# The q, k, v product of an attention layer in three one-pass products instead of one four-byte product

## The chip, the cores and the metric

One core of a Trainium2 chip. The time is the device time of one execution in microseconds (us). Before the change it is 586.07 us, the median of three runs (583.39 to 586.58).

## What is computed

Two feed-forward layers with a routed mixture of 16 experts stand around one attention layer, over 4096 tokens of width 128 in float32. The change is in the attention's first product. Cut to what matters:

```
x = x + 0.5 * ffn(layernorm(x))
# attention, on 16 sequences of 256 tokens, 16 heads of 8
h = layernorm(x)
q, k, v = split(h @ w_qkv.T)            # 128 -> 3 * 128, the product that changes
q', k' = exp(q @ rf.T / 8 - |q|), exp(k @ rf.T / 8 - |k|)    # 64 features a head
kv = sum over n of k' v ;  norm = q' . sum over n of k'
x = x + (q' kv / (norm + 1e-6)) @ w_out.T + b_out
x = x + 0.5 * ffn(layernorm(x))
```

## The kernel before

All of x lies in SBUF. The program has three stages: the first feed-forward (8 chunks of 512 tokens, each in 9 blocks j of experts), the attention (16 rows `a` of 256 tokens: one sequence a row), the second feed-forward. Each engine has its own instruction list, written out by hand and run in order; semaphores tie them. TensorE's matmuls are of two kinds. The feed-forward splits each operand into a high part of type F32R and a low part (the rest), and `three_passes` adds high by high, high by low and low by high, each a matmul of one pass over its columns. The q, k, v product, the transposes of x and some others use plain F32 operands; the profile shows such a 384-column matmul as two records.

**The attention's pipeline.** A row of the attention works on four rows at once. For the sequence `a+2` it does the layer norm (statistics by VectorE as `stats` and `meanvar`, `rstd` by GpSimd, `xn` by VectorE), the transpose of `xn` by TensorE into the PSUM bank T2 (which is the bank pY), the copy of the transposed tile into `x_t` by ScalarE (`x_t_copy`), and at the end of TensorE's row `qkv_product(a+2)`: two matmuls, one for each half t of 128 tokens, into the PSUM banks T0 and T1. Those banks hold, just before, the transposed stacks of the sequence `a+1`; ScalarE copies T0 away (`qk_r`, counted by `qk_even_ready`) and VectorE copies T1 away (`qk_r`, counted by `qk_odd_ready`). So half 0 waits for ScalarE's copy, half 1 for VectorE's:

```
def qkv_product(a):
    pe.wait_ge(xta_ready, a + 1)
    for t, bank in enumerate((T0, T1)):
        ...
            pe.wait_ge((qk_even_ready, qk_odd_ready)[t], 2 * a)
```

Behind the product in TensorE's list stands the next row: `o_product` (L1382), two feature units (L1338), and `transpose_o`, which waits for ScalarE's copy `o_sb`. When both halves are in PSUM, ScalarE copies and squares q and k (`stack`, `squares`, L624), and VectorE makes the low part of the stack (L1000), the squared norms (L1015) and `v_ones`.

VectorE's list at the end of a row is: `add_projection(a-1)` (L1051, adds the attention's result to X), `att_stats(a+3)` (L746 and L751), `kv_mask(a)` (`kv_own`, L1058), `stack_copy(a+1, 1)` (`qk_r` out of T1, L1028). In row 13, the last with a product, the statistics are those of the second feed-forward: four tiles in place of two.

Rows 0 to 13 do the products 2 to 15. Products 0 and 1 are made earlier: product 0 in the last chunk of the first feed-forward (chunk 7), behind block j = 3 of its 9 blocks, product 1 behind that chunk. In the same chunk VectorE has at j = 3, behind its two operations of the block (`weighted`, L896, and `gated`, L909), one on the random features (`rf_r`, L960); ScalarE has at j = 2 the copies `rf_r` and `ident_r`; GpSimd takes the low part `gated_lo` of each block (L428) and then the layer norm's `rstd` for sequence 1.

Of the kernel before, what the change touches and what calls it, by code (L numbers as in the profile page):

```python
# [30 lines left out]
P = 128  # L31
# [55 lines left out]
def macaron_kernel(nc, x, wall, gate_k, gate_b, wqkv, wout, b_out, rft, pair_sel, norm_sel, out):  # L87
# [3 lines left out]
    with ExitStack() as ctx:  # L91
# [61 lines left out]
        bout_rows = sb("bout_rows", [P, H])  # L153
        rf_raw = sb("rf_raw", [STACK, HG * NF])
        rf_r = sb("rf_r", [STACK, HG * NF], F32R)
        x_t = sb("x_t", [P, BT])
        squares = sb("squares", [P, 2, 2 * H])
        n2 = sb("n2", [P, 2 * 2 * HEADS])
        norm2_least = sb("norm2_least", [P, 1])
# [82 lines left out]
        ffn_x_done = sem("ffn_x_done")  # L242

        xta_ready = sem("xta_ready")
        qkv_ready = sem("qkv_ready")
        stack_hi_ready = sem("stack_hi_ready")
        squares_ready = sem("squares_ready")
# [122 lines left out]
        def _(pool):  # L370
# [53 lines left out]
            def ffn(f0, ln0):  # L424
                def lo_part(n, j):

                    pool.wait_ge(gated_hi_done, n + 1)
                    nc.gpsimd.tensor_tensor(gated_lo[:, j % 3], gated[:, j % 3], gated_hi[:, j % 3].bitcast(F32),  # L428
                                            ALU.subtract).then_inc(gated_lo_done, 1)

                def chunk(c, prev, nxt2):
                    n0 = (c + f0) * BLOCKS
                    for j in range(BLOCKS):
                        if j == (0 if prev else 1) and nxt2:
                            rstd_of(c + (2 + ln0), TILES)
                            shift_of(c + (2 + ln0), TILES, c + shift0(f0))
                        if j >= 1:
                            lo_part(n0 + (j - 1), j - 1)
                        elif prev:
                            lo_part(n0 - 1, BLOCKS - 1)  # L440
                        if before_attention(c, f0):
                            if j == 1:
                                rstd_of(LN_ATT, 2)
                            if j == 3:
                                rstd_of(LN_ATT + 1, 2)
                            if j == 6:
                                stack_dup(0)

                chunk(0, False, True)
                with pool.Fori(1, CHUNKS - 2) as c:  # L450
                    chunk(c, True, True)
                chunk(CHUNKS - 2, True, False)
                chunk(CHUNKS - 1, True, False)
                lo_part((f0 + CHUNKS) * BLOCKS - 1, BLOCKS - 1)
# [37 lines left out]
        def _(act):  # L492
# [49 lines left out]
            def ffn(f0, ln0):  # L542
# [12 lines left out]
                def chunk(c, prev, nxt, nxt2):  # L555
                    f = c + f0
                    n0, m0 = f * BLOCKS, f * PAIRS
                    for j in range(BLOCKS):
# [6 lines left out]
                        if before_attention(c, f0):  # L565
                            if j == 2:
                                act.wait_ge(rf_loaded, 16 * 13)
                                copy(rf_r[:], rf_raw[:]).then_inc(rf_ready, 1)
                                copy(ident_r[:], ident[:]).then_inc(ident_r_ready, 1)
                            if j == 3:  # L570
                                x_t_copy(0, T1)
                            if j == 4:
                                qk_hi(0, 0)
                            if j == 5:
                                qk_hi(0, 1)
                            if j == 6:
                                x_t_copy(1, T1)
# [156 lines left out]
        def _(dve):  # L734
# [142 lines left out]
            def ffn(f0, ln0):  # L877
# [6 lines left out]
                def chunk(c, prev, nxt, nxt2):  # L884
# [5 lines left out]
                    for j in range(BLOCKS):  # L890
# [58 lines left out]
                        if before_attention(c, f0):  # L949
# [6 lines left out]
                            if j == 3:  # L956
# [2 lines left out]
                                dve.wait_ge(rf_ready, 1)  # L959
                                tt(rf_r[64:96, :], rf_raw[64:96, :], rf_r[64:96, :].bitcast(F32),  # L960
                                   ALU.subtract).then_inc(rf_ready, 1)
                            if j == 4:
                                ln_apply(LN_ATT + 1, BT, 2)
                            if j == 4:
# [2 lines left out]
                            if j == 5:  # L967
                                qk_lo(0, 1)
                                v_copy(0, 1, 0)
                            if j == 7:  # L970
                                squared_norms(0)
                                att_stats(2)
# [24 lines left out]
            def qk_lo(a, t):  # L997
                bank = qkv_bank(t)
                dve.wait_ge(squares_ready, 2 * a + (t + 1))
                tt(qk_stack[:, t, :, 32:64], bank[:, 0:2 * H].rearrange("p (g d) -> p g d", g=2 * QG),  # L1000
                   qk_stack[:, t, :, 0:32].bitcast(F32), ALU.subtract).then_inc(stack_lo_ready, 1)

            def v_copy(a, t, p):
                dve.wait_ge(squares_ready, 2 * a + (t + 1))
# [56 lines left out]
            def row(a, p):  # L1061
# [18 lines left out]
                    ln_apply(a + (2 + LN_ATT), (a + 2) * BT, 2)  # L1080
                if has(a, -1):
                    add_projection(a - 1)
                if has(a, 3):
                    att_stats(a + 3)
                elif a == ROWS - 3:
# [48 lines left out]
        def _(pe):  # L1134
# [36 lines left out]
            def ffn(f0, ln0):  # L1171
# [13 lines left out]
                def chunk(c, prev, nxt, nxt2):  # L1185
# [4 lines left out]
                    for j in range(BLOCKS):  # L1190
# [62 lines left out]
                        if before_attention(c, f0):  # L1253
# [3 lines left out]
                                transpose_x(LN_ATT, T1, 2)  # L1257
                            if j == 3:

                                pe.wait_ge(small_loaded, 16 * 4)  # L1260
                                qkv_product(0)
                            if j == 4:

# [23 lines left out]
                pe.wait_ge(silu_done, (f0 + CHUNKS) * BLOCKS + SILU_CREDIT)  # L1287
                if f0 == 0:

                    pe.wait_ge(xta_ready, 2)  # L1290
                    pe.wait_ge(ident_r_ready, 1)
                    transpose_k_stack(0)

# [4 lines left out]
                    transpose_y(f0 + CHUNKS - 1)  # L1298

            def qkv_product(a):  # L1300
                pe.wait_ge(xta_ready, a + 1)
                for t, bank in enumerate((T0, T1)):
                    if not isinstance(a, int) or a > 0:

                        pe.wait_ge((qk_even_ready, qk_odd_ready)[t], 2 * a)
                    nc.tensor.matmul(bank[:, 0:3 * H], x_t[:, t * P:(t + 1) * P], wqkv_sb[:], start=True,  # L1306
                                     stop=True).then_inc(qkv_ready, 1)

            def transpose_stack(a, s, bank):

# [105 lines left out]
            def row(a, p):  # L1416
# [21 lines left out]
                    kv_product(a, 1, p)  # L1438
                if has(a, 2):
                    if has(a, 1):  # L1440
                        pe.wait_ge(xta_ready, a + 2)
                    transpose_x(a + (2 + LN_ATT), T2, 2)
                if has(a, 0):

# [100 lines left out]
```

## Time and profile before

| | |
|---|---|
| median of three runs | 586.07 us (583.39 to 586.58) |
| the profiled execution | 587.58 us, of which the span of the trace is 585.8 us |
| TensorE (PE) busy | 530.6 us, 91% of the span |
| VectorE (DVE), ScalarE (ACT), GpSimd (POOL) busy | 414.0, 404.4 and 253.5 us |
| first feed-forward, attention, second feed-forward | to about 229 us, to about 390 us, to the end |
| mean granted clock of TensorE | 0.975 of full speed |

All times are microseconds from the span's start, unless marked ns. PE is the matmul part of TensorE, PEld its weight loads, which can run under an earlier matmul. A record of a matmul ends later than the next one starts, since matmuls are pipelined: what a matmul costs is the distance from its start to the next one's start. The same holds, to a smaller extent, for VectorE and ScalarE. Text in brackets at a row's end is the idle time of the engine just ahead of it, and what ended it.

### The profile page before, as it was taken

Reading aid. Unit: us, or ns where it says so; the run is one execution under the profiler, and the core shown is the slowest. Engines: PE = TensorE matmul, PEld = TensorE weight load, DVE = VectorE, ACT = ScalarE, POOL = GpSimd, SP = SyncE. Lnnn points to the kernel's source line nnn. Section 1 sums busy time; section 2 is a strip of 40 time slices with the busy share of each in tenths; the row PEclk is TensorE's granted clock in tenths of the full one; section 3 lists DMA queues with packets and bytes.
Section 4 is the critical chain, followed back from the end, with each engine's and each line's share of the span. In section 5 each row is a group of like instructions: output and inputs, shape, how many; then the busy total and the mean of one; then the engine's idle time right before and its main releaser. Section 6 shows DMA issues by size and latency. Waiting matters only on the chain.

```text
span 585.8 us, 11872 instructions
## 1 busy us (share of the span) xinstructions
PE 530.6 (91%) x3280; PEld 404.4 (69%) x3280; DVE 414.0 (71%) x1251; ACT 404.4 (69%) x821; POOL 253.5 (43%) x287
## 2 busy tenths in 40 slices
PE   1399999999999786999999999959999999999996
PEld 0277777777778564767676767636777777777884
DVE  2787887887967743566666666557797887886853
ACT  3558777786675535788888888846678668776553
POOL 2355475564655532121222222113556465465554
PEclk9999999999999979899999999977999999999999
DMA  6310000000000000000000000000000000000001
GB/s 194 99 35 1 2 0 0 0 0 0 1 0 2 1 0 1 1 2 1 0 0 0 0 0 2 3 0 2 1 20 1 18 0 18 18 0 18 20 0 36
DMA packets 5934, 7.22 MB, mean 12 GB/s; under 512 B 904, under 2 KB 5392, under 8 KB 5904
## 3 DMA queue, kind: packets, MB, share of 16 engines
q1 hardware_dynamic: 5472, 5.10, 2.9%
q10 hardware_dynamic: 432, 1.77, 0.9%
q8 instruction: 13, 0.21, 0.2%
q14 instruction: 17, 0.14, 0.1%
HBM read 4.77 MB, written 2.10 MB: 12 GB/s over the span
## 4 chain that ended last, share of the span: by engine, by line
PE 49%; ACT 7%; DVE 4%; issue 3%; ACTq 0%; POOL 0%; POOLq 0%; DVEq 0%
PE T L1313 4%; PE T L1306 4%; PE pU L1361 3%; PE pG L1347 3%; PE pU L1382 3%; PE pU L1143 3%; PE pG L1143 2%; PE pC L1238 2%; PE pU L1145 2%; PE pU L1144 2%; PE pG L1145 2%; PE pG L1144 2%; PE pY L1143 2%; PE pY L1144 2%; PE pY L1145 2%
## 5 line engine op out<-in xcount | busy, mean ns | idle before, releaser
L428 POOL TENSOR_TENSOR gated_lo<-gated,gated_hi 128x512 fp32r<-128x512 f32 x144 | 185.6, 1293 | 146.7 <-ACT gated_hi L500 146.7
L582 ACT ACTIVATE silu_g<-pG 128x512 f32<-128x512 f32 x128 | 76.4, 597 | 88.0 <-PE pG L1145 85.7
L896 DVE TENSOR_TENSOR weighted<-pC,silu_g 128x512 f32<-128x512 f32 x128 | 88.3, 690 | 66.5 <-ACT silu_g L582 33.3
L500 ACT ACTIVATE gated_hi<-gated 128x512 fp32r<-128x512 f32 x144 | 90.0, 625 | 12.4 <-DVE gated L909 12.2
L909 DVE TENSOR_TENSOR gated<-pU,weighted 128x512 f32<-128x512 f32 x128 | 88.5, 691 | 6.8 <-DVE weighted L896 3.1
L1143 PE MATMUL pU<-x_hi,w_hi 128*128 (+1 forms) x144 | 59.2, 411 | 3.1 <-DVE gated L909 3.1
L1143 PE MATMUL pY<-gated_hi,w_hi 128*128 128x512 f32 x144 | 56.9, 395 | 2.0 <-POOL gated_lo L428 2.0
L1145 PE MATMUL pU<-x_hi,w_lo 128*128 (+1 forms) x144 | 57.7, 401 | 0.0
L1144 PE MATMUL pU<-x_lo,w_hi 128*128 (+1 forms) x144 | 57.6, 400 | 0.0
L1143 PE MATMUL pG<-x_hi,w_hi 128*128 (+1 forms) x128 | 57.3, 448 | 0.0
L1145 PE MATMUL pY<-gated_hi,w_lo 128*128 128x512 f32 x144 | 56.4, 392 | 0.0
L1144 PE MATMUL pY<-gated_lo,w_hi 128*128 128x512 f32 x144 | 56.4, 391 | 0.0
L1238 PE MATMUL pC<-combine_t,sel_r 128*128 128x512 f32 x128 | 51.8, 405 | 2.4 <-ACT combine_t L500 2.4
L1144 PE MATMUL pG<-x_lo,w_hi 128*128 (+1 forms) x128 | 51.7, 404 | 0.0
L1145 PE MATMUL pG<-x_hi,w_lo 128*128 (+1 forms) x128 | 51.5, 403 | 0.0
L467 POOL TENSOR_TENSOR X<-X,bout_rows 128x256 f32 (+1 forms) x16 | 11.7, 730 | 81.4 <-DVE X L1051 81.4
L651 ACT ACTIVATE silu_g<-pG 128x512 f32<-128x512 f32 x64 | 38.5, 603 | 8.4 <-PE pG L1347 7.5
L644 ACT ACTIVATE exp_k<-pG 128x512 f32<-128x512 f32 x64 | 35.0, 609 | 2.9 <-PE pG L1338 2.9
L1143 PEld LDWEIGHTS pU<-x_hi,w_hi 128*128 128x128 f32 x144 | 27.9, 193 | 11.3 <-DVE gated L909 5.4
L1143 PEld LDWEIGHTS pY<-gated_hi,w_hi 128*128 128x128 f32 x144 | 27.3, 190 | 9.6 <-POOL gated_lo L428 3.7
L1313 PE MATMUL T<-ident_r,stack 128*104 128x128 f32 x256 | 30.3, 262 | 3.1 <-DVE stack L1024 2.2
L1145 PEld LDWEIGHTS pU<-x_hi,w_lo 128*128 128x128 f32 x144 | 27.9, 194 | 6.3
(152 smaller groups left out, 1087.0 us busy)
## 6 DMA issues: line engine op xcount, KB each, us to landing
X<-x_dram SPq DMA_DIRECT2D x8, 256.0 KB, 2.8
out_dram<-X SPq DMA_DIRECT2D x8, 256.0 KB, 2.1
exp_k<-wall_dram ACTq DMA_DIRECT2D x1, 576.0 KB, 5.4
silu_g<-wall_dram ACTq DMA_DIRECT2D x1, 576.0 KB, 7.3
gated<-wall_dram ACTq DMA_DIRECT2D x1, 576.0 KB, 10.5
sel_raw<-pair_sel_dram SPq DMA_DIRECT2D x4, 128.0 KB, 8.2
wqkv_sb<-wqkv_dram SPq DMA_DIRECT2D x1, 192.0 KB, 2.8
rf_raw<-rft_dram SPq DMA_DIRECT2D x12, 2.0 KB
```

The costliest lines, as they stand in the source:

```text
L428: nc.gpsimd.tensor_tensor(gated_lo[:, j % 3], gated[:, j % 3], gated_hi[:, j % 3].bitcast(F32), ALU.subtract).then_inc(gated_lo_done, 1)
L500: return nc.scalar.activation(o, i, ACT.Copy)
L582: nc.scalar.activation(silu_g[:, j % 4], pG[:, j % 2], ACT.Silu).then_inc(silu_done, 1)
L644: nc.scalar.activation(exp_k[:, cols], pG[:, u % 2], ACT.Exp, scale=NF ** -0.5).then_inc(exp_done, 1)
L651: nc.scalar.activation(exp_q[:, u * CT:(u + 1) * CT], pG[:, u % 2], ACT.Exp, scale=NF ** -0.5).then_inc(exp_done, 1)
L896: tt(weighted[:, j % 2], pC[:], silu_g[:, j % 4], ALU.mult).then_inc(s_used, 1)
L909: tt(gated[:, j % 3], up, factor, ALU.mult).then_inc(gated_done, 1)
L1143: nc.tensor.matmul(o, w_h, x_h, start=start, stop=False)
L1144: nc.tensor.matmul(o, w_h, x_l, start=False, stop=False)
L1145: return nc.tensor.matmul(o, w_l, x_h, start=False, stop=stop)
L1238: nc.tensor.matmul(pC[:], sel_r[:, j * P:(j + 1) * P], combine_t[:], start=True, stop=True).then_inc(c_ready, 1)
L1313: last = nc.tensor.matmul(bank[0:STACK, i * BT + t * P:i * BT + (t + 1) * P], stack[:, 2 * QG * t + 2 * s + i, :], ident_r[:], start=True, ...
```

## The change

The product no longer takes `x_t` and `wqkv_sb` as F32. The weights are split once, in chunk 7: ScalarE writes the high part `wqkv_hi` (F32R) at j = 2, GpSimd the low part `wqkv_lo` at j = 3. The transposed x is split for each sequence: ScalarE's copy now writes `x_t` as F32R, which is the high part, and a new operation of VectorE, `x_tl_part`, reads the PSUM bank and `x_t` and writes the rest into `x_tl`. The product of each half is three matmuls of one pass by `three_passes`, and it waits for `xtl_ready`, which `x_tl_part` counts, instead of `xta_ready`. Product 0 also waits for `wqkv_lo_ready`.

```
@@ GpSimd, ffn, chunk 7 @@
                             if j == 3:
+                                pool.wait_ge(wqkv_hi_ready, 1)
+                                nc.gpsimd.tensor_tensor(wqkv_lo[:], wqkv_sb[:], wqkv_hi[:].bitcast(F32),
+                                                        ALU.subtract).then_inc(wqkv_lo_ready, 1)
                                 rstd_of(LN_ATT + 1, 2)
@@ ScalarE, ffn, chunk 7 @@
                                 copy(rf_r[:], rf_raw[:]).then_inc(rf_ready, 1)
+                                act.wait_ge(small_loaded, 16 * 4)
+                                copy(wqkv_hi[:], wqkv_sb[:]).then_inc(wqkv_hi_ready, 1)
                                 copy(ident_r[:], ident[:]).then_inc(ident_r_ready, 1)
@@ VectorE, ffn, chunk 7: behind rf_r at j == 3, and at j == 6 @@
+                            if j == 3:
+                                x_tl_part(0, T1)
...
+                            if j == 6:
+                                x_tl_part(1, T1)
@@ VectorE, new @@
+            def x_tl_part(a, bank=T2):
+                dve.wait_ge(xta_ready, a + 1)
+                if not isinstance(a, int) or a > 0:
+                    dve.wait_ge(qkv_ready, 2 * a)
+                tt(x_tl[:], bank[:, 0:BT], x_t[:].bitcast(F32), ALU.subtract).then_inc(xtl_ready, 1)
@@ VectorE, row(a, p) @@
                 if has(a, -1):
                     add_projection(a - 1)
+                if has(a, 2):
+                    x_tl_part(a + 2)
                 if has(a, 3):
                     att_stats(a + 3)
@@ TensorE @@
                             if j == 3:
-                                pe.wait_ge(small_loaded, 16 * 4)
+                                pe.wait_ge(wqkv_lo_ready, 1)
                                 qkv_product(0)
...
             def qkv_product(a):
-                pe.wait_ge(xta_ready, a + 1)
+                pe.wait_ge(xtl_ready, a + 1)
...
-                    nc.tensor.matmul(bank[:, 0:3 * H], x_t[:, t * P:(t + 1) * P], wqkv_sb[:], start=True,
-                                     stop=True).then_inc(qkv_ready, 1)
+                    tok = slice(t * P, (t + 1) * P)
+                    three_passes(bank[:, 0:3 * H], x_t[:, tok], x_tl[:, tok], wqkv_hi[:],
+                                 wqkv_lo[:]).then_inc(qkv_ready, 1)
```

The first place is VectorE's list at the end of row 13, before the change. `xn` is the layer norm, X the sum with the attention's result, `kv_own` the masked key-value product, `qk_r` the copy out of T1 that half 1 of the product waits for.

```order
L1028 CAST qk_r<-T 104x512
L759 TENSOR_SCALAR xn<-X,meanvar,rstd 128x128 x2
L1051 TENSOR_TENSOR X<-pC,X 128x256
L746 BN_STATS stats<-X 128x6 x4
L751 BN_AGGR meanvar<-stats 128x2 x4
L1058 TENSOR_TENSOR kv_own<-pU,head_mask 128x256
L1028 CAST qk_r<-T 104x512
```

After the change (the line numbers are those of the new file):

```order
L1050 CAST qk_r<-T 104x512
L770 TENSOR_SCALAR xn<-X,meanvar,rstd 128x128 x2
L1073 TENSOR_TENSOR X<-pC,X 128x256
L1023 TENSOR_TENSOR x_tl<-pY,x_t 128x256
L757 BN_STATS stats<-X 128x6 x4
L762 BN_AGGR meanvar<-stats 128x2 x4
L1080 TENSOR_TENSOR kv_own<-pU,head_mask 128x256
L1050 CAST qk_r<-T 104x512
```

`x_tl` now stands behind the sum on X and ahead of the statistics, the mask and the copy out of T1. Rows 0 to 12 have it at the same place, with two statistics in place of four.

The second place is GpSimd's list in chunk 7, before the change, from the `gated_lo` of the preceding blocks through the two layer norms of the attention:

```order
L377 TENSOR_SCALAR vareps<-meanvar 128x2
L380 TENSOR_TENSOR rstd<-vareps,minus_half 128x2
L428 TENSOR_TENSOR gated_lo<-gated,gated_hi 128x512 x2
L377 TENSOR_SCALAR vareps<-meanvar 128x2
L380 TENSOR_TENSOR rstd<-vareps,minus_half 128x2
L428 TENSOR_TENSOR gated_lo<-gated,gated_hi 128x512 x3
```

After the change:

```order
L383 TENSOR_SCALAR vareps<-meanvar 128x2
L386 TENSOR_TENSOR rstd<-vareps,minus_half 128x2
L434 TENSOR_TENSOR gated_lo<-gated,gated_hi 128x512 x2
L452 TENSOR_TENSOR wqkv_lo<-wqkv_sb,wqkv_hi 128x384
L383 TENSOR_SCALAR vareps<-meanvar 128x2
L386 TENSOR_TENSOR rstd<-vareps,minus_half 128x2
L434 TENSOR_TENSOR gated_lo<-gated,gated_hi 128x512 x3
```

The low part of the weights stands behind the second `gated_lo` of the pair (that of block 2, done at j = 3) and ahead of the layer norm for sequence 1. TensorE's list keeps its order: six matmuls of 384 columns stand where two stood.

## Rows read from the trace of the kernel before

**Rows 1.** Windows: busy us of each engine in a stretch, granted clock.

```profile
275.00:285.00 10.00, 9.95 (x103) 7.23 (x101) 6.82 (x23) 8.71 (x22) 2.28 (x4) 1.00 0.00 0
```

**Rows 2.** Chain of waits through row 4, to the next product.

```profile
278.95 1.54 PE T L1306 x4
280.50 1.04 PE pU L1382 x16
```

**Rows 3.** The product's line, all 32 products (64 records of TensorE).

```profile
L1306 PE MATMUL T<-wqkv_sb,x_t x64: 485/486/590, 199.0 to 366.8; 128*128 128x384 f32 x64
...
  DVE qk_r L1028: 4.7, 15
```

**Rows 4.** Timeline, TensorE and its weight loads in row 4, around the product.

```profile
278.94 1.56 PE L1306 MATMUL T<-wqkv_sb,x_t 128*128 128x384 f32 x4
279.50 0.38 PEld L1306 LDWEIGHTS T<-wqkv_sb,x_t 128*128 128x128 f32 x2 [0.27 <-DVE qk_r L1028]
...
280.43 0.85 PE L1382 MATMUL pU<-silu_g,kv_own 128*32 128x256 f32 x12
```

**Rows 5.** Timeline, VectorE in the same stretch of row 4.

```profile
277.32 0.42 DVE L1051 TENSOR_TENSOR X<-pC,X 128x256 f32 x1 [1.32 <-PE pC L1407]
277.66 0.48 DVE L746 BATCH_NORM_STATS2 stats<-X 128x6 f32 x2
...
278.46 0.39 DVE L1058 TENSOR_TENSOR kv_own<-pU,head_mask 128x256 f32<-128x256 f32 x1
278.77 0.68 DVE L1028 CAST qk_r<-T 104x512 fp32r<-104x512 f32 x1
```

**Rows 6.** Timeline, ScalarE in the same stretch.

```profile
277.52 0.39 ACT L500 ACTIVATE x_t<-pY 128x256 f32<-128x256 f32 x1
...
278.26 0.62 ACT L500 ACTIVATE qk_r<-T 104x512 fp32r<-104x512 f32 x1
```

**Rows 7.** Timeline, TensorE: two 512-column one-pass matmuls; two of 256.

```profile
192.19 0.39 PE L1143 MATMUL pG<-x_hi,w_hi 128*128 128x512 f32 x1
...
192.42 0.39 PE L1144 MATMUL pG<-x_lo,w_hi 128*128 128x512 f32 x1
...
281.77 0.40 PE L1338 MATMUL pG<-rf_r,qk_r 104*128 104x256 f32 x2
...
278.68 0.28 PE L1338 MATMUL pG<-rf_r,qk_r 104*128 104x256 f32 x1
```

**Rows 8.** Timeline, TensorE: two records of one product.

```profile
279.69 0.81 PE L1306 MATMUL T<-wqkv_sb,x_t 128*128 128x384 f32 x2
```

**Rows 9.** Timeline, row 13, where VectorE takes statistics of four tiles.

```profile
364.04 0.39 ACT L500 ACTIVATE x_t<-pY 128x256 f32<-128x256 f32 x1
364.06 0.86 DVE L746 BATCH_NORM_STATS2 stats<-X 128x6 f32<-128x128 f32 x4
...
366.42 0.30 PEld L1306 LDWEIGHTS T<-wqkv_sb,x_t 128*128 128x128 f32 x2 [0.61 <-DVE qk_r L1028]
...
367.26 1.07 PE L1382 MATMUL pU<-silu_g,kv_own 128*32 128x256 f32 x16
```

**Rows 10.** Timeline, last chunk of the first feed-forward, around product 0.

```profile
198.80 1.27 POOL L428 TENSOR_TENSOR gated_lo<-gated,gated_hi 128x512 fp32r<-128x512 f32 x1 [2.82 <-ACT gated_hi L500]
199.00 1.45 PE L1306 MATMUL T<-wqkv_sb,x_t 128*128 128x384 f32 x4
...
200.04 0.23 POOL L377 TENSOR_SCALAR vareps<-meanvar 128x2 f32<-128x2 f32 x1
...
200.16 0.42 DVE L960 TENSOR_TENSOR rf_r<-rf_raw,rf_r 32x256 fp32r<-32x256 f32 x1
```

**Rows 11.** Windows (columns as in rows 1): TensorE idle, and just after.

```profile
194.60:199.00 4.40, 2.55 (x13) 2.16 (x13) 3.75 (x9) 2.10 (x4) 1.58 (x3) 1.00 0.00 0
202.80:204.60 1.80, 0.00 (x0) 0.00 (x0) 1.77 (x6) 0.06 (x1) 0.87 (x1) 1.00 0.00 0
205.00:208.00 3.00, 3.00 (x10) 2.46 (x9) 0.00 (x0) 1.01 (x2) 0.00 (x0) 0.50 0.00 0
```

More of the change, by code:

```diff
@@ L155, in macaron_kernel @@
         rf_r = sb("rf_r", [STACK, HG * NF], F32R)
-        x_t = sb("x_t", [P, BT])
+        x_t = sb("x_t", [P, BT], F32R)
+        x_tl = sb("x_tl", [P, BT], F32R)
+        wqkv_hi = sb("wqkv_hi", [P, 3 * H], F32R)
+        wqkv_lo = sb("wqkv_lo", [P, 3 * H], F32R)
         squares = sb("squares", [P, 2, 2 * H])
@@ L244, in macaron_kernel @@
         xta_ready = sem("xta_ready")
+        xtl_ready = sem("xtl_ready")
+        wqkv_hi_ready = sem("wqkv_hi_ready")
+        wqkv_lo_ready = sem("wqkv_lo_ready")
         qkv_ready = sem("qkv_ready")
@@ L1288, in ffn @@
                 if f0 == 0:
-                    pe.wait_ge(xta_ready, 2)
+                    pe.wait_ge(xtl_ready, 2)
                     pe.wait_ge(ident_r_ready, 1)
@@ L1440, in row @@
                     if has(a, 1):
-                        pe.wait_ge(xta_ready, a + 2)
+                        pe.wait_ge(xtl_ready, a + 2)
                     transpose_x(a + (2 + LN_ATT), T2, 2)
```

## The prediction

> **What bounds the kernel now.** I read the page's busy shares first. TensorE is the busiest engine by far, so I looked for the stretch of the attention rows in the view by windows: there it is busy 9.95 of 10 us, at a granted clock of 1.00, with VectorE at 6.8 and ScalarE at 8.7 [rows 1]. The chain of waits runs through the product and straight on into the next row's `o_product` [rows 2], so a shorter product looks like time saved. But the view of the product's line says what starts it: in 15 places its weight load was released last by VectorE's copy `qk_r` out of T1 [rows 3]. The timelines of row 4 show how close that is. Half 0 starts at 278.94, when ScalarE's copy out of T0 has ended (278.26 + 0.62 = 278.88) [rows 4, 6]. VectorE's copy out of T1 ends at 278.77 + 0.68 = 279.45, and the weight load of half 1 starts at 279.50, 0.05 later, after waiting for it [rows 4, 5]. So in an attention row two things end almost together: TensorE's half 0 and VectorE's copy out of T1. The rows repeat every 9.65 us (`o_product` starts at 280.43 in row 4 and at 367.26 in row 13 [rows 4, 9]), with 14 products in them, numbers 2 to 15.
>
> **What the product gives back.** One record of the F32 product costs the distance to the next: two of them last 0.81 and one 0.486, so 0.323 us [rows 3, 8]; a product of one half is two records, 0.645. A one-pass matmul of 512 columns costs 192.42 - 192.19 = 0.227 (0.23 as the rows round it; several in sequence give 0.227), one of 256 columns 0.40 - 0.28 = 0.12 [rows 7]. No row has 384 columns; the middle of the two is 0.173, and three of them are 0.52. The bounds are 0.12 and 0.227 each, but 256 and 512 lie so evenly about 384 that I keep 0.173 and allow 0.01. A half gets 0.126 shorter. The Trainium skill, FP8 and Floating Point Precision, says that a true FP32 matmul is 4 passes, high and low by high and low. The trace agrees with that in size: 4 x 384 columns at 2.4 GHz are 0.64. By passes alone three would cost 0.48 in place of my 0.52, and the sum below would be 0.6 us lower.
>
> **What VectorE's new operation costs in a row.** `x_tl_part` reads a PSUM bank and SBUF, 128x256, like L1051, which lasts 0.42; the next operation starts 277.66 - 277.32 = 0.34 after it [rows 5]. It stands ahead of the statistics, the mask and the copy out of T1, all in order on VectorE. It also waits for `x_t`, which ScalarE ends at 277.52 + 0.39 = 277.91 [rows 6]. Today the statistics start at 277.66, without that wait. So:
> - `x_tl_part` starts at about 277.94 (0.03 later, somewhat less than the 0.05 between VectorE's copy and the weight load) and the statistics at 278.28, 0.62 later than 277.66: 0.28 of waiting and 0.34 of work.
> - Nothing between there and the copy out of T1 is idle, so the copy ends at 279.45 + 0.62 = 280.07, and half 1's weight load starts at 280.12.
> - From that load to `o_product` row 13 gives the price, since there the load came so late that nothing hid it: 367.26 - 366.42 = 0.84 [rows 9]. With one-pass matmuls it is 0.84 - 0.126 = 0.72.
> - `o_product` then starts at 280.84 in place of 280.43 [rows 4]: **+0.41 us a row**. The shorter half 0 gives nothing, because TensorE then stands idle from about 279.57 to 280.12, with `o_product` and the feature units queued behind the product.
>
> What hangs on it moves with it. ScalarE takes half 1 when it is done, squares it, VectorE then takes the squared norms, and all the rest of the row follows TensorE; so the next row starts from the same pattern. Nothing of the 0.41 is taken back within a row: I see no wait there that is fed by an engine which doesn't move.
>
> Row 13 is a trial of this in the trace of before: its statistics take four tiles, and its copy out of T1 comes late enough that half 1 waits 0.61 [rows 9]. With the change its statistics start after `x_t` (364.04 + 0.39 = 364.43), at 364.80 in place of 364.06: 0.74 later, less 0.126, so +0.61. Row 0 has an emptier VectorE and costs 0.36 by the same steps. The rows 1 to 12 cost 12 x 0.41 = 4.9. Together **+5.9 us**. The unknown in it is the distance behind `x_tl_part`: 0.31 (278.77 - 278.46, behind `kv_own`, another one of 256 columns with a PSUM operand) to 0.42 (no overlap), which is -0.4 to +1.1 us over 14 rows.
>
> **What chunk 7 costs.** There product 0 runs at 199.00, and block 4 waits behind it in TensorE's list [rows 10]. It will wait for two new things. On VectorE `x_tl_part(0)` stands behind `rf_r` (200.16): start at 200.50, end 200.92. On GpSimd `wqkv_lo` starts where the layer norm starts now, at 200.04, behind a `gated_lo` of 1.27 us [rows 10]; for 384 of 512 columns I take three quarters, 0.95, so it ends at 201.0 (the upper bound is 1.27, so 201.3; were it free, VectorE's 200.92 would decide). So the product starts at 201.05 in place of 199.00. Its first matmul also waits for its own weight load, 0.11 (the product of row 4 lasts 1.56, which is 0.486 + 3 x 0.323 and 0.11 more [rows 4]), and six passes are 1.04: block 4 begins at 202.2, where now it begins at 199.00 + 4 x 0.323 = 200.29. **+1.9 us** (1.8 to 2.2). ScalarE's `silu` and VectorE's operations of block 4 follow TensorE, so it isn't given back. ScalarE's `wqkv_hi` (about 0.4, between two copies; ScalarE's next instruction waits for TensorE) and `x_tl_part(1)` at j = 6 (VectorE idle for over 1 us there) I cost at nothing; without that cover they would be 0.4 and 0.34. Product 1 waits for nothing new: -0.13.
>
> **The sum.** 5.9 + 1.9 - 0.1 = +7.7 us. The profiled execution took 587.58, so it would be 595.3; that execution is 1.5 above the median of three, so I predict **593.8 us**. With the bounds above and the spread of the three runs, this case's own range is 592 to 596.
>
> **Rivals.**
> 1. *The copy out of T1 isn't late* (not slower). If `x_tl_part` delayed it by less than about 0.1, TensorE would decide: half 0 ends 0.126 earlier and half 1 is 0.126 shorter. Even then today's weight load at 279.50 is the floor: `o_product` at 279.50 + 0.72 = 280.22, so only -0.2 a row, -2.8 in 14. With chunk 7 that is 587.58 - 2.8 + 1.9 - 0.1 = 586.6, or 585.1 at the median: no change that can be measured. For it speaks that VectorE is idle for 1.32 ahead of L1051 [rows 5]; against it, that `x_t` is only there at 277.91, after that idle time. The point from which it decides is the copy's end at about 279.5. Chance 0.09.
> 2. *The same, and chunk 7's stall is hidden too*: 583.0, faster by half a per cent. It needs `wqkv_lo` and `x_tl_part(0)` before 199, though VectorE's `rf_r` is at 200.16. Chance 0.04.
> 3. *TensorE's clock falls once more.* Ahead of 205 TensorE was idle for 1.8 us and more, and then ran at 0.50, 1.2 GHz; an idle stretch of the same length in 194.6 to 199 left it at 1.00 [rows 11]. The new stall of 2 us in chunk 7 comes between those two, and each fall costs 3.0 us of matmuls at half speed, 1.5 us. One or two more give 595.3 to 596.8. The Trainium skill, TensorE: Matmul & The Clock Gate, on how the gate bites in real kernels, says that a matmul burst too short against the waits between bursts starts cold each time. The trace shows that for one of these two stretches. In the rows, where the new idle time is 0.55 at a time, I expect it to stay at 1.00. Chance 0.22.
> 4. *Only chunk 7 is hidden*, the rows pay: 591.9. Chance 0.05.
>
> The forecast itself has 0.60.
>
> **How the numbers follow.** A measurement of this kernel tells half a per cent, 2.9 us, from no change. Slower by over that is everything above 589.0: forecast, rivals 3 and 4, 0.60 + 0.22 + 0.05 = 0.87. Within it rival 1 with 0.09, faster rival 2 with 0.04. The range reaches from a little below rival 4 to the upper end of rival 3: 590.5 to 597.
>
> **What would show it.** In the profile after, the rows should repeat every 10.05 us in place of 9.65; the weight load of half 1 should start 1.2 after half 0's first in place of 0.56, released by VectorE's `qk_r`, TensorE should be busy 9.4 to 9.5 of 10 us, and the products' matmuls should be 0.17 apart. VectorE should start `x_tl` within 0.05 of the end of `x_t`. In chunk 7 TensorE should stand for 2 us with `wqkv_lo` as releaser. I am wrong if VectorE's copy out of T1 still ends about 0.5 after half 0 starts, as now,, or if some later wait of the row shrinks by 0.4.

## The result, and the profile after

| | before | after |
|---|---|---|
| median (lowest to highest) of six runs each | 586.00 us (583.39 to 586.58) | 597.28 us (594.27 to 597.93) |
| the profiled execution, and its span | 587.58, 585.8 us | 597.93, 595.0 us |
| TensorE, VectorE busy | 530.6, 414.0 us | 530.4, 420.7 us |

The ratio is 1.0195 with an interval of 1.0166 to 1.0224, that is 11.4 us slower (9.7 to 13.1). Forecast were 593.8 us and a range of 590.5 to 597.0: slower was right, but the loss was 11 us and not 7.7, and the median lies 0.3 above the range.

The page of the changed kernel, its busy line:

```profile
PE 530.4 (89%) x3312; PEld 408.5 (69%) x3312; DVE 420.7 (71%) x1267; ACT 405.5 (68%) x822; POOL 255.0 (43%) x288
```

TensorE's busy time is almost unchanged in a span 9.2 us longer; what was added is idle time. First the stretch of one row, by windows (us, then busy us of PE, PEld, DVE, ACT and POOL with their instructions, granted clock, DMA):

```profile
285.69:295.77 10.08, 9.54 (x104) 7.20 (x100) 6.80 (x23) 8.42 (x20) 2.29 (x5) 1.00 0.00 0
```

TensorE is busy 9.54 of 10.08 us, where it was 9.95 of 10 [rows 1], at the same clock. Row 4 shows the hole. TensorE's matmuls in the timeline of the changed kernel (start, duration, instruction, idle time before it and its releaser):

```profile
282.68 0.45 PE L1167 MATMUL T<-wqkv_hi,x_t 128*128 128x384 f32 x1
282.96 0.34 PE L1168 MATMUL T<-wqkv_lo,x_t 128*128 128x384 f32 x1
283.14 0.34 PE L1169 MATMUL T<-wqkv_hi,x_tl 128*128 128x384 f32 x1
283.96 0.44 PE L1167 MATMUL T<-wqkv_hi,x_t 128*128 128x384 f32 x1 [0.49 <-DVE qk_r L1050]
284.25 0.34 PE L1168 MATMUL T<-wqkv_lo,x_t 128*128 128x384 f32 x1
284.42 0.34 PE L1169 MATMUL T<-wqkv_hi,x_tl 128*128 128x384 f32 x1
284.69 1.07 PE L1407 MATMUL pU<-silu_g,kv_own 128*32 128x256 f32 x16
```

VectorE in the same stretch, which answers to [rows 5]:

```profile
281.06 0.42 DVE L1073 TENSOR_TENSOR X<-pC,X 128x256 f32 x1 [1.32 <-PE pC L1432]
281.78 0.43 DVE L1023 TENSOR_TENSOR x_tl<-pY,x_t 128x256 fp32r<-128x256 f32 x1 [0.30 <-ACT x_t L509]
282.12 0.48 DVE L757 BATCH_NORM_STATS2 stats<-X 128x6 f32 x2
...
282.92 0.39 DVE L1080 TENSOR_TENSOR kv_own<-pU,head_mask 128x256 f32<-128x256 f32 x1
283.23 0.68 DVE L1050 CAST qk_r<-T 104x512 fp32r<-104x512 f32 x1
```

And ScalarE's copy, which answers to [rows 6]:

```profile
281.26 0.39 ACT L509 ACTIVATE x_t<-pY 128x256 fp32r<-128x256 f32 x1
```

The matmuls of 384 columns stand 0.17 to 0.18 apart, so the product itself is as short as forecast. But half 1 starts 1.28 us after half 0, because VectorE's copy out of T1 ends at 283.91. It is late by what stands ahead of it: `x_t` ends at 281.26 + 0.39 = 281.65, `x_tl` starts 0.13 after that, and the statistics start at 282.12, 1.06 after the sum on X, where without the new operation they start 0.34 after it [rows 5]. The sum per line over the rows (busy us, mean ns, idle time before) shows how much waiting that makes in all:

```profile
L1167 PE MATMUL T<-wqkv_hi,x_t 128*128 128x384 f32 x28 | 12.3, 438 | 7.1 <-DVE qk_r L1050 6.8
```

That is the line for the 28 halves of the 14 products in the rows: 6.8 us of waiting for `qk_r`. Before it was 4.7 us in weight loads, 15 times, over the whole program [rows 3], most of which an earlier matmul still covered. The chain of waits, through the end of row 4 (start, us, what), goes through VectorE where it went straight from the product to `o_product` [rows 2]:

```profile
282.95 0.10 DVE kv_own L1080
283.05 0.17 issue
283.23 0.69 DVE qk_r L1050
283.92 0.04 issue
283.96 0.44 PE T L1167
```

In the last chunk of the first feed-forward, the timelines of GpSimd, VectorE and TensorE, which answer to [rows 10]:

```profile
198.21 1.27 POOL L434 TENSOR_TENSOR gated_lo<-gated,gated_hi 128x512 fp32r<-128x512 f32 x1 [2.82 <-ACT gated_hi L509]
199.43 0.99 POOL L452 TENSOR_TENSOR wqkv_lo<-wqkv_sb,wqkv_hi 128x384 fp32r<-128x384 f32 x1
200.39 0.40 POOL L383 TENSOR_SCALAR vareps<-meanvar 128x2 f32<-128x2 f32 x1
```

```profile
199.56 1.14 DVE L971 TENSOR_TENSOR rf_r<-rf_raw,rf_r 32x256 fp32r<-32x256 f32 x1
200.74 0.42 DVE L1023 TENSOR_TENSOR x_tl<-T,x_t 128x256 fp32r<-128x256 f32 x1
```

```profile
201.31 0.41 PE L1167 MATMUL T<-wqkv_hi,x_t 128*128 128x384 f32 x1 [2.74 <-DVE x_tl L1023]
```

TensorE stands still 2.74 us. The releaser is VectorE's `x_tl`, not GpSimd's `wqkv_lo`, which ended at 200.42, 0.9 us before the product's first matmul. And VectorE's `rf_r` takes 1.14 us where it took 0.42.

**The books.** From VectorE's `weighted` of block 0 to that of block 4, chunk 7 takes 14.75 us in place of 12.00: **+2.75**. From there to VectorE's sum on X in row 14 (that of sequence 13), which stands behind the last product, the shift grows from 2.13 to 8.87: **+6.74** for the rows. From one sum on X to the next, rows 2 to 11 repeat every 10.11 us in place of 9.60, +0.52 each; the rows outside this loop cost +0.25 (row 0), +0.35 (row 1), +0.36 (row 12) and +0.61 (row 13). The remaining +0.3 is in the second feed-forward. Together 9.8; the first 0.6 of the shift is of the other sign and arises at the start-up, so the spans differ by 9.2.

### The profile page after: what moved, and what is told of

It is laid out like the page before. It is cut to its first block, busy times and chain, and to the rows that moved or that the text cites. A ratio compares the mean times of both kernels' runs of the same rounds, so it can differ in the third digit from the quotient of the medians.

```text
span 595.0 us, 11979 instructions
## 1 busy us (share of the span) xinstructions
PE 530.4 (89%) x3312; PEld 408.5 (69%) x3312; DVE 420.7 (71%) x1267; ACT 405.5 (68%) x822; POOL 255.0 (43%) x288
## 4 chain that ended last, share of the span: by engine, by line
PE 41%; DVE 8%; ACT 8%; issue 5%; ACTq 0%; DVEq 0%; POOL 0%; POOLq 0%
PE pU L1386 3%; PE pU L1407 3%; PE T L1338 3%; PE pU L1167 2%; PE pG L1167 2%; PE pC L1262 2%; PE pG L1372 2%; PE pU L1169 2%; PE pU L1168 2%; PE pG L1169 2%; PE pG L1168 2%; PE pY L1167 2%; PE pY L1168 2%; PE pY L1169 2%; DVE qk_r L1050 2%
## 5 line engine op out<-in xcount | busy, mean ns | idle before, releaser
L1167 PEld LDWEIGHTS pU<-x_hi,w_hi 128*128 128x128 f32 x144 | 27.9, 193 | 11.3 <-DVE gated L920 5.4
L469 POOL TENSOR_SCALAR stack<-stack 128x512 fp32r<-128x512 f32 x16 | 9.9, 621 | 54.9 <-ACT stack L509 46.3
```

Source lines behind the costliest of these rows:

```text
L1167: nc.tensor.matmul(o, w_h, x_h, start=start, stop=False)
```

## The experiments

Each stands against the changed kernel as its base, unless said otherwise; ratios are to the kernel before. "13 rows" is the time from the sum on X of sequence 0 (in row 1) to that of sequence 13 (in row 14), 125.15 us before, "blocks 0 to 4" that of chunk 7 (12.00 before), both in the profiled execution. The clock is the mean granted clock over the timed runs of the kernel, and over those of the kernel before beside them.

| kernel | median us | ratio (interval) | 13 rows | blocks 0 to 4 | clock, and before |
|---|---|---|---|---|---|
| the change | 597.28 | 1.0195 (1.0166 to 1.0224) | +6.48 | +2.75 | 0.975 |
| e1 | 594.67 | 1.0153 (1.0108 to 1.0199) | +5.78 | +4.3 | 0.980, 0.977 |
| e2 | 586.79 | 1.0014 (0.9991 to 1.0037) | -3.32 | +4.1 | 0.975, 0.977 |
| e3 | 590.58 | 1.0084 (1.0053 to 1.0115) | +1.62 | +4.3 | 0.978, 0.977 |
| e4 | 586.97 | 1.0029 (1.0014 to 1.0044) | -2.49 | +2.66 | 0.975, 0.977 |
| e5 | 596.02 | 1.0165 (1.0135 to 1.0195) | +6.46 | +5.4 | 0.975, 0.976 |
| e6 | 593.69 | 1.0129 (1.0105 to 1.0153) | +6.51 | +2.1 | 0.974, 0.976 |
| e7 | 583.09 | 0.9964 (0.9942 to 0.9986) | -3.32 | +0.71 | 0.974, 0.976 |
| e8 | 585.37 | 0.9999 (0.9981 to 1.0016) | -0.31 | 0.00 | 0.976, 0.976 |
| e9 | 582.40 | 0.9967 (0.9950 to 0.9985) | -3.35 | +0.02 | 0.974, 0.978 |
| e10 | 593.25 | 1.0149 (1.0123 to 1.0174) | +6.52 | +0.02 | 0.974, 0.978 |
| e11 | 595.44 | 1.0184 (1.0156 to 1.0211) | +6.55 | +4.3 | 0.976, 0.978 |

The figures over 4 for blocks 0 to 4 (and e6's 2.1) hold a fall of the clock inside that stretch; it is spoken of under e11. The row times given below are those of rows 2 to 11.

**e1, the order of two waits.** `x_tl_part` waits for `x_t` first and then for the product before. Here the two are swapped:

```
             def x_tl_part(a, bank=T2):
-                dve.wait_ge(xta_ready, a + 1)
                 if not isinstance(a, int) or a > 0:
                     dve.wait_ge(qkv_ready, 2 * a)
+                dve.wait_ge(xta_ready, a + 1)
```

> The changed kernel with the two waits ahead of the new VectorE operation in the other order: first the one that has long been met (qkv_ready), then the one that comes late (xta_ready). Theory (the order of the waits leaves 0.13 us from the end of x_t to the start of x_tl, where 0.03 was forecast): the distance falls to 0.03 to 0.05, and every attention row of the loop gets 0.08 to 0.10 shorter (10.13 to about 10.04 us), 1.2 us in all, 596.0. Rival (the 0.13 belongs to ScalarE's write of the new type, or to reading PSUM behind ScalarE): the distance stays 0.13 and the time 597.3.

In its timelines ScalarE's `x_t` of a row ends at 289.18 + 0.39 = 289.57, and VectorE:

```profile
289.18 0.39 ACT L509 ACTIVATE x_t<-pY 128x256 fp32r<-128x256 f32 x1
```

```profile
289.61 0.42 DVE L1023 TENSOR_TENSOR x_tl<-pY,x_t 128x256 fp32r<-128x256 f32 x1 [0.20 <-ACT x_t L509]
```

The gap is 0.04 in place of 0.13, and rows 2 to 11 repeat every 10.02 us: +0.42 against before, where the prediction had +0.41. The 13 rows gain 0.7 us and not the 1.2 of the expectation, because the gap was 0.13 in ten rows only. The ratios of e1 and of the change, 1.0153 and 1.0195, overlap by their intervals; it is the rows that tell them apart.

The order in the source is not the cause by itself. In rows 0, 1, 12 and 13 of the changed kernel, which are written out and not in the loop, the late wait stands first too, and `x_tl` starts 0.03 after `x_t`. ScalarE and VectorE in row 13 (372.29 + 0.39 = 372.68):

```profile
372.29 0.39 ACT L509 ACTIVATE x_t<-pY 128x256 fp32r<-128x256 f32 x1
372.71 0.42 DVE L1023 TENSOR_TENSOR x_tl<-pY,x_t 128x256 fp32r<-128x256 f32 x1 [0.31 <-ACT x_t L509]
```

In e1's written-out rows the gap is 0.10, and in e7, which has e1's order too, it is 0.10 in every row (273.35 + 0.39 = 273.74):

```profile
273.35 0.39 ACT L510 ACTIVATE x_t<-pY 128x256 fp32r<-128x256 f32 x1
273.85 0.42 DVE L1023 TENSOR_TENSOR x_tl<-pY,x_t 128x256 fp32r<-128x256 f32 x1 [0.27 <-ACT x_t L510]
```

The records of the traces name what carries the wait for `x_t`, and the gap follows that each time. When `x_tl` carries it itself (the written-out rows of the changed kernel, the loop of e1), the gap is 0.03 to 0.04. When a separate semaphore instruction ahead of it does (21 ns long; e1's written-out rows, all rows of e7 and e9), it is 0.10. When the register operation that works out the other wait's target does (45 ns, at 281.69 in row 4 of the changed kernel; rows 2 to 11 there), it is 0.13.

**e2, the statistics ahead of the sum on X.** They then run in the 1.32 us in which VectorE waits for the projection anyway.

```
+                if has(a, 3):
+                    att_stats(a + 3)
                 if has(a, -1):
                     add_projection(a - 1)
                 if has(a, 2):
                     x_tl_part(a + 2)
-                if has(a, 3):
-                    att_stats(a + 3)
```

(row 13's statistics move with them.)

> The changed kernel with att_stats(a+3) moved ahead of add_projection(a-1) in VectorE's row, into the 1.3 us in which VectorE waits for TensorE; x_tl_part then directly precedes the mask and the copy out of T1. Theory (the cost in the rows is that x_tl_part's wait and work push the copy out of T1): the copy ends 0.6 to 0.7 earlier, half 1 follows half 0 at once, rows of about 9.45 us in place of 10.13, -9 us, 588 in all, that is the rows below those of the kernel before and only chunk 7's cost left. Rival (the cost lies in the product itself or in x_tl being late for half 0): rows stay above 10 us, 597.

VectorE, TensorE's weight load and its matmuls, in the timelines of row 4:

```profile
279.06 0.42 DVE L1023 TENSOR_TENSOR x_tl<-pY,x_t 128x256 fp32r<-128x256 f32 x1 [0.30 <-ACT x_t L509]
279.42 0.43 DVE L1080 TENSOR_TENSOR kv_own<-pU,head_mask 128x256 f32<-128x256 f32 x1
279.76 0.68 DVE L1050 CAST qk_r<-T 104x512 fp32r<-104x512 f32 x1
```

```profile
279.96 0.19 PEld L1167 LDWEIGHTS T<-wqkv_hi,x_t 128*128 128x128 f32 x1 [0.19 <-ACT qk_r L509]
```

```profile
280.42 0.34 PE L1169 MATMUL T<-wqkv_hi,x_tl 128*128 128x384 f32 x1
280.60 0.34 PE L1167 MATMUL T<-wqkv_hi,x_t 128*128 128x384 f32 x1
```

The copy ends at 280.44, half 1 follows half 0 without a hole, and a row takes 9.36 us: 0.75 less than in the changed kernel and 0.24 less than before. The loss of the rows was the late copy, all of it. The gain of 0.24 is about what both shorter halves are worth once they count (2 x 0.126). The change also lets TensorE's transpose of the next `xn` wait for `x_tl` in place of `x_t`, since `x_tl` reads the bank that it overwrites; e2 keeps that wait, so it costs nothing that shows.

**e3, the low part behind the statistics.** VectorE's wait for `x_t` then has cover, its 0.34 of work stays.

```
-                if has(a, 2):
-                    x_tl_part(a + 2)
                 if has(a, 3):
                     att_stats(a + 3)
+                if has(a, 2):
+                    x_tl_part(a + 2)
```

> The changed kernel with x_tl_part one place later, behind the statistics and ahead of the mask. The wait for x_t is then filled by the statistics, the 0.34 of its work stays ahead of the copy out of T1. Theory: of the 0.72 by which the copy out of T1 is late, 0.34 remains, rows of about 9.75 us (9.605 + 0.13), 5 us less than the changed kernel, 592. Rival (only the wait matters, or only the work): rows of 9.4 or of 10.1 us.

```profile
281.15 0.25 DVE L762 BATCH_NORM_AGGREGATE meanvar<-stats 128x2 f32<-128x6 f32 x2 [0.16 <-DVE stats L757]
281.32 0.41 DVE L1023 TENSOR_TENSOR x_tl<-pY,x_t 128x256 fp32r<-128x256 f32 x1
281.65 0.41 DVE L1080 TENSOR_TENSOR kv_own<-pU,head_mask 128x256 f32<-128x256 f32 x1
```

In VectorE's timeline `x_tl` waits for nothing, and the next operation starts 0.33 after it. Rows 9.745, +0.15: the changed kernel's +0.52 is 0.37 of waiting and 0.15 of work that nothing takes up.

**e4, no low part in the rows.** This kernel leaves out the low part of x in products 2 to 15: VectorE doesn't make it, TensorE waits for `x_t` instead, and its third pass reads what product 1 left in `x_tl`. TensorE's wait ahead of the next transpose goes back to `x_t` as well.

```
-                if has(a, 2):
-                    x_tl_part(a + 2)
...
-                pe.wait_ge(xtl_ready, a + 1)
+                if isinstance(a, int) and a < 2:
+                    pe.wait_ge(xtl_ready, a + 1)
+                pe.wait_ge(xta_ready, a + 1)
```

> The changed kernel without x_tl_part in the attention rows: TensorE waits for x_t and still does three passes, the third with what sequence 1 left in x_tl, so the low part of x is left out of the products 2 to 15. It prices the passes alone. Theory: the copy out of T1 ends as in the kernel before, 0.5 after half 0's start, which is the floor for half 1; a row gets 0.2 shorter than before (9.4 in place of 9.605), the whole 597.3 - 14 x 0.7 = 587.5. Rival (one-pass matmuls of 384 columns save nothing here): rows of 9.6 us and 590.

Rows 9.41 us, -0.19 against before: the three passes alone are a gain. Rival 1 of the prediction had put this floor at -0.2.

**e5, the low part of the weights one block earlier.** GpSimd's `wqkv_lo` moves from j = 3 to j = 2, behind the `gated_lo` of that block in its list.

```
-                            if j == 3:
+                            if j == 2:
                                 pool.wait_ge(wqkv_hi_ready, 1)
                                 nc.gpsimd.tensor_tensor(wqkv_lo[:], ...)
+                            if j == 3:
                                 rstd_of(LN_ATT + 1, 2)
```

> The changed kernel with GpSimd's low part of the weights at block 2 of chunk 7 in place of block 3, in GpSimd's idle time. Theory (in the profile after, rf_r on VectorE takes 1.14 us in place of 0.42 because GpSimd's wqkv_lo runs beside it): rf_r is back at 0.42, x_tl(0) starts 0.72 earlier and block 4 of chunk 7 with it, 0.7 us less than the changed kernel. Rival (rf_r is slow because of what stands behind it, the wait of x_tl): it stays at 1.14 and nothing is gained.

`rf_r` is back at 0.42 us, but the neighbour that `wqkv_lo` has now pays. VectorE's layer norm `xn` and GpSimd, in the timelines:

```profile
194.00 2.23 DVE L771 TENSOR_SCALAR xn<-X,meanvar,rstd 128x128 f32<-128x128 f32 x2 [1.07 <-POOL rstd L386]
```

```profile
193.94 1.26 POOL L434 TENSOR_TENSOR gated_lo<-gated,gated_hi 128x512 fp32r<-128x512 f32 x1
195.16 0.99 POOL L452 TENSOR_TENSOR wqkv_lo<-wqkv_sb,wqkv_hi 128x384 fp32r<-128x384 f32 x1
```

`xn` took 1.54 us in the kernel before and in the changed one, and takes 2.23 here, until 0.1 after `wqkv_lo` is done. No gain that can be measured against the changed kernel.

**e6, e5 and `x_tl_part(0)` at j = 2, behind `att_stats(1)`.**

```
                             if j == 2:
                                 att_stats(1)
+                                x_tl_part(0, T1)
...
-                            if j == 3:
-                                x_tl_part(0, T1)
```

> As the one before, and x_tl(0) stands ahead of block 3's two operations on VectorE. Theory: product 0 follows TensorE's block 3 at once, block 4 starts 2.7 us earlier than in the changed kernel, 594.6; and if the stall in chunk 7 also is what puts TensorE's clock down more often than in the kernel before (the runs of the kernel before have a mean granted clock of 0.977, those of the changed kernel 0.972 to 0.975), the clock returns to 0.977 and the time is 592.5 to 593. Rival (the clock falls because of the short idle times in the rows): the clock stays at 0.973 and the time is 594.6.

`xn` is at 2.23 again and the rows are those of the changed kernel. Blocks 0 to 4 lose 2.1 us, with a fall of the clock among them; in e7, with the same chunk 7 and no fall there, they lose 0.71. The clock did not return to 0.977: its mean over six runs is 0.974.

**e7, e1, e2 and e6 together.** The edits of the rows beside those of e6:

```
                 if has(a, 3):
                     att_stats(a + 3)
                 if has(a, -1):
                     add_projection(a - 1)
                 if has(a, 2):
                     x_tl_part(a + 2)
```

> All at once: statistics ahead of add_projection in the rows, the waits in the other order, the weights' low part and x_tl(0) early in chunk 7. Theory: rows of 9.37 us as with the statistics ahead alone (586.8), chunk 7 2.5 to 2.7 shorter, the clock back at 0.977: 582.5 to 584, 2 us below the kernel before (585.2 to 586.0). Rival (the gain of the passes is taken by the clock): 585 to 586.

583.09 us, ratio 0.9964 (0.9942 to 0.9986). It is the first that beats the kernel before, by 0.4%. The time is in the expected range, but the clock, 0.974, is not the expected 0.977, and chunk 7 keeps 0.71.

**e8, the control: the kernel before with its statistics ahead of the sum on X.**

```
+                if has(a, 3):
+                    att_stats(a + 3)
                 if has(a, -1):
                     add_projection(a - 1)
-                if has(a, 3):
-                    att_stats(a + 3)
```

> The kernel before with the statistics ahead of add_projection, the control for that edit. Theory: in the kernel before TensorE decides the row, with 0.08 us between VectorE's copy and its need, so the earlier copy gives nothing in the rows 1 to 12 and 0.3 in row 13: 585.0, same. Rival (the order of VectorE's list was a cost of its own): rows shorter than 9.6 us, and 2 us or more gained.

The rows stay at 9.59 us and the ratio is 0.9999. The new order of the statistics gains nothing by itself, outside row 13 (0.3 us); what the rows of e2, e7 and e9 gain over the kernel before comes from the shorter product.

**e9, e7 with GpSimd's `wqkv_lo` behind VectorE's `xn`.**

```
                                 pool.wait_ge(wqkv_hi_ready, 1)
+                                pool.wait_ge(xn_ready, LN_ATT + 1)
                                 nc.gpsimd.tensor_tensor(wqkv_lo[:], ...)
```

> The version with all edits, and GpSimd's wqkv_lo now also waits until VectorE's layer norm xn of sequence 0 is written. Theory (VectorE's xn took 2.23 us in place of 1.54 because GpSimd's wqkv_lo ran behind gated_lo, both beside it; operations of VectorE that read PSUM aren't slowed): xn is back at 1.54, the stretch of chunk 7 from block 0 to block 4 is 12.0 to 12.1 us in place of 12.7, and the time 0.6 lower, 582.4. Rival (GpSimd's work slows every operation of VectorE that runs beside it): weighted, at 0.68 to 0.69, gets longer and nothing is gained.

VectorE and GpSimd, in the timelines of chunk 7:

```profile
193.38 1.54 DVE L772 TENSOR_SCALAR xn<-X,meanvar,rstd 128x128 f32<-128x128 f32 x2 [1.07 <-POOL rstd L386]
194.84 0.68 DVE L909 TENSOR_TENSOR weighted<-pC,silu_g 128x512 f32<-128x512 f32 x1
```

```profile
195.07 1.02 POOL L453 TENSOR_TENSOR wqkv_lo<-wqkv_sb,wqkv_hi 128x384 fp32r<-128x384 f32 x1 [0.49 <-DVE xn L772]
```

`xn` is back at 1.54, and blocks 0 to 4 take 12.02 us: chunk 7's loss is gone, to the last 0.02. `weighted` and `gated`, which read PSUM, stay at 0.68 and 0.69 with `wqkv_lo` beside them. 582.40 us, ratio 0.9967: this version beats both kernels, by 2.0 us (0.3%) and by about 13.

**e10, only chunk 7 mended: e6 with that wait.**

```
+                                pool.wait_ge(xn_ready, LN_ATT + 1)
```

> The changed kernel with chunk 7 alone mended in the same way (weights' low part late in block 2, x_tl(0) ahead of block 3), rows as changed. Theory: the stall of product 0 (2.75 us between blocks 0 and 4 in the profile after) is gone but for 0.1, while the rows keep their 6.7: 597.3 - 2.65 = 594.6, or a ratio of 1.0130 to 1.0150 to the kernel before. Rival (the rows' idle time also lowers TensorE's clock): a mean clock at or below 0.973 and 595.5 or more.

Blocks 0 to 4 take 12.02, the rows pay +6.52, the ratio is 1.0149. Against e11, which ran beside it, the medians are 2.2 us apart. The mean clock is 0.974 with the stall gone and 0.976 in e11 with the stall, which speaks against the stall as what makes it lower than the 0.978 of the kernel before.

**e11, the changed kernel once more, unchanged,** to have it beside e9 and e10.

> The changed kernel once more, beside many runs of the kernel before, to settle the size of the whole. The two traces account for 2.7 in chunk 7, 6.7 in the rows, 9.5 in all; the medians were 11.3 apart with an interval of 9.7 to 13.1. If the 9.5 is all: a ratio of 1.016 and equal mean clocks. If TensorE's clock adds 1.5 to 2 us: a ratio of 1.019 to 1.020 with a mean clock 0.003 lower than that of the kernel before.

Ratio 1.0184, 10.8 us (9.1 to 12.3): the first result holds. It lies between the two cases of the expectation, with a mean clock 0.0015 below that of the kernel before. Its windows of chunk 7 (TensorE idle, then the next stretch):

```profile
198.00:201.00 3.00, 0.27 (x2) 0.30 (x3) 2.49 (x4) 0.00 (x0) 2.92 (x4) 1.00 0.01 3
201.80:205.00 3.20, 3.20 (x10) 2.53 (x9) 0.00 (x0) 1.90 (x6) 0.32 (x1) 0.50 0.00 0
```

The same of the changed kernel's first profile:

```profile
198.60:201.20 2.60, 0.00 (x0) 0.00 (x0) 2.46 (x4) 0.00 (x0) 2.52 (x4) 1.00 0.01 3
201.30:204.60 3.30, 3.29 (x16) 2.82 (x16) 0.29 (x1) 1.93 (x5) 0.35 (x2) 1.00 0.00 0
207.00:210.00 3.00, 3.00 (x10) 2.52 (x10) 0.00 (x0) 0.81 (x2) 0.00 (x0) 0.50 0.00 0
```

The same program, after the same stall, ran on at 1.00 (2.4 GHz) in one execution and at 0.50 (1.2 GHz) in the other, where that cost 16.26 - 14.75 = 1.5 us in blocks 0 to 4. But the fall is not added to the others; it stands in place of a later one. From block 4 to the first sum on X, in e11 and in the changed kernel's first profile:

```profile
205.26:248.44 43.18, 34.11 (x241) 25.91 (x240) 22.08 (x59) 23.48 (x50) 10.90 (x13) 0.92 0.00 1
204.31:250.64 46.33, 36.77 (x241) 28.10 (x240) 22.09 (x59) 24.15 (x53) 11.48 (x13) 0.85 0.00 1
```

e11 takes 3.15 us less here, at 0.92 in place of 0.85. From block 0 to that sum it takes 59.44 us, the changed kernel's first profile 61.08, the kernel before 58.08 and e8, whose chunk 7 is that of the kernel before, 56.49. So where the falls lie moves this stretch by over 1.5 us with no edit to it.

## Why the prediction went wrong, step by step

- **The mechanism held.** TensorE's half 1 waits for VectorE's copy out of T1, which `x_tl` makes late; half 0's gain is lost in that wait; nothing of it is given back in the row. e2 takes the copy out of the way, and the whole loss of the rows goes. e4 excludes the passes as the cause, and e8 shows that the order of the statistics gives nothing to the kernel before.
- **The passes: right.** 0.17 to 0.18 apart for 0.173, and from half 1's weight load to `o_product` 284.69 - 283.96 = 0.73 for 0.72.
- **VectorE's work: right.** 0.34 from `x_tl` to the statistics; e3 0.33.
- **The start of `x_tl` after `x_t`: mis-sized in ten rows.** The step said "0.03 later, somewhat less than the 0.05 between VectorE's copy and the weight load". Measured is 0.03 in rows 0, 1, 12 and 13, and 0.13 in rows 2 to 11, where a register operation ahead of `x_tl` carries the wait (e1). Rows 1 to 12 cost 5.9 in place of 4.9, row 13 cost 0.61 as forecast, row 0 0.25 in place of 0.36: 6.74 in place of 5.9. In e1, where the gap is 0.04 in the loop, its rows cost +0.42 each, as forecast.
- **Chunk 7: a term missing.** The step let `rf_r` last its old 0.42 us [rows 10] with `wqkv_lo` beside it. It took 1.14, and `x_tl(0)` started 1.18 after it where 0.34 was taken: 0.84 more, of which 0.08 was covered, since the forecast let `wqkv_lo` decide. Another 0.07 is the start of the product's weight load, 0.12 after `x_tl`'s end (200.74 + 0.42 = 201.16) where 0.05 was taken. That is the 0.85 by which the step was short, +2.75 in place of +1.9. It also named the wrong releaser. `wqkv_lo` itself was well sized, 0.99 for 0.95.
- **The base: right.** The forecast is the median of before plus 7.7, and the measured medians are 11.3 apart. The two profiled executions show less, 10.4 (9.2 in the span), because the one of before lay 1.5 above its median and the one after 0.65 above.
- **Left out.** The traces have 2.0 of the 3.6 us that the forecast is short: 0.85 in the rows, 0.85 in chunk 7, 0.3 in the second feed-forward, which no term had. Two more pieces are seen only over many runs. The mean clock of the six runs after is 0.9747, that of the kernel before beside the experiments 0.9755 to 0.9778. Over 59 runs of the kernel before, 0.001 of mean granted clock goes with 0.37 us (a straight line through times and clocks, correlation -0.72), so this is 0.3 to 1.1 us. And the device time is longer than the span by 1.8 us in each of those 59 runs, but by 2.2 on average (1.8 to 3.0) in the six runs after: 0.4 us more. The measured loss (9.7 to 13.1) doesn't tell what is then left from none. What lowers the clock and what lengthens the time outside the span stays open. e9 fits the same way: its traces promise -3.3, the medians show -2.0, its clock is 0.004 below that of the runs beside it (1.5 us by the line), and it has 2.1 outside the span.
- **Rival 3, the clock: not as it was told.** It had one or two more falls behind the stall. In the two profiled executions of the result the clock is the same, 1.00 from block 0 to block 4 and 0.85 from there to the first sum on X. In e11, and in e1 to e3, it fell right behind the stall, but in e11 that fall was made up for by a later one less. In e5's profiled execution it was not: block 4 is 17.44 us behind block 0 and the first sum on X another 46.33, as in the changed kernel, so there rival 3's extra fall is seen once. And the mean clock stays low where the stall is gone: 0.974 in e9 and e10, beside 0.978 for the kernel before.
- **Rivals 1, 2 and 4 fell.** Neither the rows nor chunk 7 were hidden.

## What to carry to other kernels

Before an operation is shortened, ask what starts it; an operation added ahead of that releaser costs its wait as well as its work, each time. Behind two other operations `x_tl` cost its work alone (e3); with those two moved into an idle time that was there already, it cost nothing that shows (e2). Where one instruction has several waits, look in the trace at what carries the one that comes last: it is cheapest on the instruction itself, and the order in the source doesn't settle that. Where two engines work side by side, take the durations from a place where they do so already, not from where one is alone.

## What the runs showed of the hardware

- **VectorE beside GpSimd.** VectorE's `rf_r`, with both inputs in SBUF, took 0.42 us beside GpSimd's small `vareps` and `rstd` (128x2) and 1.14 beside GpSimd's `wqkv_lo`: it ended 0.28 after that one had, and GpSimd's next operation then took 0.40 in place of 0.23. `xn`, one input and the output in SBUF, two tiles, took 1.54 beside one GpSimd operation and 2.23 beside two, while the pair takes 0.59 in the rows. `weighted`, with one input in PSUM, didn't change (0.68). The Trainium skill, GPSIMD Engine Reference, section Specifications, says that GpSimd shares its SBUF interfaces with VectorE and that they contend with VectorE's instructions in a 2-port mode or with two SBUF inputs. The traces agree in so far as the two operations between tiles in SBUF were stretched and the one with an input in PSUM was not; in which mode `xn` ran no trace here shows. By this rule the stretched `rf_r` could have been foreseen; the prediction didn't weigh it.
- **Two waits of one operation** (VectorE, `x_tl`, 14 rows of the changed kernel, of e1, e7 and e9). From the late event to the start of the operation it took 0.03 to 0.04 us when the operation carries the late wait itself, 0.10 when a semaphore instruction ahead of it does, 0.13 when a register operation does.
- **The clock is not the same from run to run.** The mean granted clock of 59 runs of one program lay between 0.972 and 0.982, and their times between 583.0 and 588.0 us.
